# A two-layer image kernel: attention tables and mixing put into one block, four tiles for x, and layer 1's first loads moved beside it

## The chip, the cores and the metric

The kernel runs on one core of one Trainium2 chip. The metric is device time in microseconds. TensorE is written PE (its weight loads PEld), VectorE DVE, ScalarE ACT, GpSimd POOL and SyncE SP.

## The reference

x is 2 images of 384 channels, 128 by 128 pixels, fp32. Layer 0 is channel attention, layer 1 a filter in the frequency domain with a gated convolution. Each is added to its input.

```python
def layer0(x):                       # x = x + layer0(gn(x)); gn is GroupNorm, 32 groups
    qkv = dwconv3x3(einsum('bchw,oc->bohw', x, w_qkv), w_dw)
    q, k, v = split(qkv, 3)          # 8 heads of 48 channels, n = 128*128 pixels
    q, k = l2norm(q), l2norm(k)      # over the pixels
    attn = einsum('bhcn,bhdn->bhcd', q, k) * temperature      # 48 x 48 a head
    out = 0
    for kk, a in zip([24, 32, 36, 38], [a1, a2, a3, a4]):
        out += a * einsum('bhcd,bhdn->bhcn', topk_softmax(attn, kk), v)
    return einsum('bchw,oc->bohw', out, w_proj)

def layer1(x):                       # x = x + layer1(gn(x))
    t = einsum('bchw,oc->bohw', x, w_in)
    t = irfft2(rfft2(t in 8x8 blocks) * fft_filter)
    t = dwconv3x3(t, w_dw)
    x1, x2 = halves(t)
    return einsum('bchw,oc->bohw', gelu(x1) * x2, w_out)
```

## The kernel before, in words

The program is a row of blocks. Every engine ends a block before any of them begins the next. Within a block each engine has a queue of its own in the order of the code, and engines wait for one another by semaphores. Loads and stores are issued on SP's queue, the stores of x1 on ACT's. A chunk is 8 rows of the image, 1024 pixels of all 384 channels as three groups of 128 (`T` = 3), 16 chunks an image (`C`), 32 in all. A loop `over_chunks` writes out the first and last two chunks of an image and puts pairs between them into a hardware loop.

1. **Statistics** of x for the first GroupNorm, on DVE, straight from loads of two chunks (`st_x`).
2. **Attention**: projection to q, k and v, the 3x3 convolutions, the Gram matrices of q and k in SBUF (`gram`, the products of two heads together, 96 by 96) and the sums of squares; v goes to memory (`v_scratch`).
3. **Tables**. From `squares` come the scales `rn` of q and k (one number a channel, channels on the partitions). The 48 by 48 logits want the two heads of a pair at partitions 0 and 64, the q scale on the partitions and the k scale along the columns. So `gram` and `rn` are written to memory (`gram_scratch`, `norm_scratch`) and read back in the new layout as `qk`, `qn` and `kn`. DVE makes the logits, takes 40 largest values in five rounds of `max` and four of `match_replace`, ACT the exponentials, DVE the four masked softmaxes and their sum `mixed`. TensorE multiplies it with `w_proj` (`wp`), once for each pair of heads and image, ACT copies the result (`mt`), and it is written to memory (`mix_scratch`).
4. **Mixing**. The matrix is read back (`mix`) and split in two parts for fp32r matmuls, `mix_high` and `mix_low` (three matmuls high x high, low x high, high x low stand for one in fp32). For every chunk: load v (`vs`), DVE casts it to `v_high`, POOL subtracts to get `v_low`, TensorE makes 54 matmuls of 512 columns into two PSUM tiles in turn (`up`), DVE adds x (`p_x`, two tiles) in place, takes `bn_stats` for the second GroupNorm, and ACT issues the store of x1 (`x_scratch`). At the end come the coefficients `gn1` of both images (`norm_coefficients`).
5. **Layer 1**. Its weights are loaded, `w_in` is split, POOL clears the window `f_u` and the tile `f_xr`, the first chunk of x1 is loaded (`f_xw`, one tile), normalised and cast by ACT, split by POOL, and then come 17 slots an image in a hand-written schedule (`over_slots`), each with 8 blocks of projection, transform and filter, the convolutions, the gate and the output projection.

What makes SP wait for tiles in the mixing block is this (`after` is a wait, `load_v` stands ahead of it):

```python
after(sp, counted, (i - 1) * T)
after(sp, x1_stored[s], (b * C + c - s) * 8)
sp.dma_start(xs[:, s], xv[b][:, :, bass.ds(c * CW, CW)]).then_inc(x_loaded[s], 16)
```

## Time and profile before

| | |
|---|---|
| Time, median of 3 runs | 4116.1 us (4114.63 to 4116.62) |
| Profiled execution: its time, its span | 4122.65 us, 4120.8 us |
| Granted TensorE clock, mean over the span | 0.952 |
| Busy: PE, DVE, POOL, ACT | 84%, 83%, 72%, 66% |
| Moved by DMA | 499.72 MB, mean 121 GB/s |

Durations are read from the profiled execution. Its span begins with the first instruction and ends with the last; the time of the run lies 1.85 us above it. The rows give times from the span's start. A busy PE is not one at its peak, since matmuls are pipelined.

### The profile page before, as it was taken

The numbers are of one execution on the slowest core, as the hardware profiler recorded it, in microseconds if no ns is written. First come the engines' busy times: TensorE is split into PE (matmuls) and PEld (weight loads), VectorE is DVE, ScalarE is ACT, GpSimd is POOL, SyncE is SP. The second block draws the span as 40 slices with busy tenths as digits, with TensorE's granted clock in tenths as the row PEclk, the third lists the DMA queues.
The fourth block names the chain that finished last, engine by engine and source line by source line (L and its number), as shares of the span: only waits on it lengthen the run. The fifth ranks groups of instructions, "written<-read, shape, count | busy, mean of one in ns | idle before, by whom it ended". The sixth has DMA issues, their size and how long they took to land. (4 is left out here: it accounts for less than half of the span.)

```text
span 4120.8 us, 58266 instructions
## 1 busy us (share of the span) xinstructions
PE 3477.8 (84%) x18270; PEld 2784.9 (68%) x18270; DVE 3434.0 (83%) x3518; ACT 2706.3 (66%) x3890; POOL 2955.6 (72%) x1312
## 2 busy tenths in 40 slices
PE   0199999999969999999997189895899998999997
PEld 0188787788758778788785067774776675766664
DVE  7699999999978999999998456665488888688888
ACT  0088988988867988898987100000678777777775
POOL 0288998989977988998987045453577777677775
PEclk9999999999979999999998589997899999999998
DMA  8412122122111122122111188885233333333332
GB/s 355 183 68 77 59 75 75 60 71 78 62 52 61 66 70 77 60 74 77 59 59 46 52 299 314 330 313 220 91 126 133 134 126 125 109 122 135 137 123 96
DMA packets 202221, 499.72 MB, mean 121 GB/s; under 512 B 18612, under 2 KB 97348, under 8 KB 195780
## 3 DMA queue, kind: packets, MB, share of 16 engines
q1 hardware_dynamic: 189252, 447.49, 29.8%
q10 hardware_dynamic: 12800, 50.33, 3.1%
q8 instruction: 62, 1.02, 0.1%
q14 instruction: 107, 0.88, 0.1%
HBM read 307.16 MB, written 152.87 MB: 112 GB/s over the span
## 5 line engine op out<-in xcount | busy, mean ns | idle before, releaser
L761 DVE SCALAR_TENSOR_TENSOR banks<-u,taps,banks 128x1024 f32<-128x1024 f32 (+2 forms) x1428 | 1694.1, 1223 | 72.8 <-ACT banks L564 52.6
L695 POOL TENSOR_TENSOR pool_y<-pool_y,product 128x1024 f32<-128x1024 f32 (+1 forms) x544 | 1281.5, 2356 | 193.9 <-ACT product L564 112.7
L450 PE MATMUL banks<-x_high,wq_high 128*128 128x512 f32 x1728 | 729.2, 422 | 29.8 <-POOL x_low L678 29.8
L1465 POOL TENSOR_TENSOR f_y<-f_y,f_product 128x1024 f32<-128x1024 f32 (+1 forms) x272 | 617.7, 2271 | 188.4 <-ACT f_product L1384 161.7
L564 ACT ACTIVATE product<-u,taps 128x1024 f32<-128x1024 f32 (+1 forms) x680 | 747.5, 1127 | 5.4 <-POOL pool_y L695 3.9
L450 PE MATMUL banks<-x_high,wq_low 128*128 128x512 f32 x1728 | 686.5, 397 | 0.0
L450 PE MATMUL banks<-x_low,wq_high 128*128 128x512 f32 x1728 | 685.7, 397 | 0.0
L1524 DVE SCALAR_TENSOR_TENSOR banks<-f_u,taps,banks 128x1024 f32<-128x1024 f32 (+1 forms) x510 | 626.5, 1228 | 8.9 <-ACT banks L1384 1.2
L552 ACT COPY u<-banks 128x512 f32<-128x512 f32 x576 | 348.8, 606 | 186.7 <-PE banks L450 186.7
L1045 POOL TENSOR_TENSOR v_low<-vs,v_high 128x1024 fp32r<-128x1024 f32 x96 | 228.0, 2403 | 334.7 <-DVE v_high L1060 334.7
L450 PEld LDWEIGHTS banks<-x_high,wq_high 128*128 128x128 f32 x1728 | 329.7, 191 | 87.8 <-issue 29.9
L450 PEld LDWEIGHTS banks<-x_low,wq_high 128*128 128x128 f32 x1728 | 327.1, 189 | 80.3
L450 PEld LDWEIGHTS banks<-x_high,wq_low 128*128 128x128 f32 x1728 | 329.6, 191 | 57.6
L466 PEld LDWEIGHTS banks<-u,lead_diag 128*128 128x128 f32 x2580 | 322.1, 191 | 58.0 <-ACT lead_y L614 23.6
L1290 PE MATMUL banks<-wi_high,f_high 128*128 128x384 f32 x768 | 337.3, 439 | 23.0 <-POOL f_low L1453 22.6
L1453 POOL TENSOR_TENSOR f_low<-f_xw,f_high 128x1024 fp32r<-128x1024 f32 x96 | 238.6, 2486 | 164.0 <-ACT f_high L1354 164.0
L466 PE MATMUL banks<-u,lead_diag 128*128 128x128 f32 x2580 | 334.6, 276 | 17.5 <-ACT lead_y L614 9.6
L478 PE MATMUL banks<-identity,y 128*128 128x128 f32 x1536 | 247.7, 284 | 108.8 <-DVE y L761 58.7
L173 ACT ACT_TABLE_LOAD x2 | 2.6, 1283 | 500.1 <-DVE gn_var L153 499.3
L1513 DVE TENSOR_TENSOR spectra<-banks,filt_sb 128x384 f32<-128x384 f32 x256 | 141.3, 552 | 224.0 <-PE banks L1305 198.6
L695 POOL TENSOR_TENSOR lead_y<-lead_y,product 128x1024 f32<-128x1024 f32 (+1 forms) x136 | 312.1, 2295 | 20.1 <-POOL pool_y L695 2.1
L1384 ACT ACTIVATE f_product<-f_u,taps 128x1024 f32<-128x1024 f32 (+1 forms) x272 | 295.9, 1105 | 0.1
(128 smaller groups left out, 6930.6 us busy)
## 6 DMA issues: line engine op xcount, KB each, us to landing
st_x<-in_x SPq DMA_DIRECT2D x16, 3072.0 KB, 10.0
a_x<-in_x SPq DMA_DIRECT2D x32, 1536.0 KB, 7.0
vs<-v_scratch SPq DMA_DIRECT2D x32, 1536.0 KB, 12.2
p_x<-in_x SPq DMA_DIRECT2D x32, 1536.0 KB, 8.5
x_scratch<-p_x ACTq DMA_DIRECT2D x32, 1536.0 KB, 10.2
f_xw<-x_scratch SPq DMA_DIRECT2D x32, 1536.0 KB, 6.6
f_xr<-x_scratch SPq DMA_DIRECT2D x30, 1536.0 KB, 6.7
out<-f_xr SPq DMA_DIRECT2D x30, 1536.0 KB, 5.6
```

The costliest lines, as they stand in the source:

```text
L450: last = nc.tensor.matmul(up[h], w[:, k, t * P:(t + 1) * P], xp[:, s, k, h * HALF:(h + 1) * HALF], start=(k == 0 and i == 0), stop=(k == T ...
L466: last = nc.tensor.matmul(lead_ps, lead_diag[:, tap, :], u[:, LEAD, r + tap // 3, tap % 3:tap % 3 + W], start=(tap == LEAD_TAPS[0]), stop= ...
L478: last = nc.tensor.transpose(turned[:, at * P:(at + 1) * P], y[:, d % 2, r * W:(r + 1) * W], identity[:])
L552: nc.scalar.copy(u[:, t, 2 + h * R // 2:2 + (h + 1) * R // 2, 1:1 + W], rows).then_inc(u_written, 1)
L564: return nc.scalar.activation(image(to, r0, r1), shifted(t, tap, r0, r1), ACT.Copy, scale=taps[:, t, tap:tap + 1])
L695: nc.gpsimd.tensor_tensor(to, to, product[:, ADDED.index((e, i)) % PRODUCTS, 0:r1 * W], ALU.add).then_inc(pooled, 1)
L761: nc.vector.scalar_tensor_tensor(image(to, r0, r1), shifted(t, tap, r0, r1), taps[:, t, tap:tap + 1], image(acc[d % 2], r0, r1), ALU.mult, ...
L1290: last = nc.tensor.matmul(s1_ps[j % 2], xp[:, odd, t, j * P:(j + 1) * P], w[:, t, :], start=(t == 0 and i == 0), stop=(t == T - 1 and i == 2))
L1384: return nc.scalar.activation(rows_of(to, rows), shifted(t, s, tap, rows), ACT.Copy, scale=taps[:, t, tap:tap + 1])
L1453: nc.gpsimd.tensor_tensor(in_blocks(x_low[:, s, t, :]), blocked(xw[:, t, :]), in_blocks(x_high[:, s, t, :]).bitcast(F32), ALU.subtract).th ...
L1465: nc.gpsimd.tensor_tensor(to, to, product[:, i % PRODUCTS, 0:height(c) * W], ALU.add).then_inc(pooled, 1)
L1524: nc.vector.scalar_tensor_tensor(rows_of(to, rows), shifted(t, s, tap, rows), taps[:, t, tap:tap + 1], rows_of(acc, rows), ALU.mult, ALU.a ...
```

## The change

The edits, in the order of the program:

- **Start.** `temperature` and `a1` to `a4` are loaded in the statistics block, on SP ahead of the loads of x.
- **One block for tables and mixing.** Its first part moves no table through memory. POOL builds selection matrices `sel` (parts of the identity, for the six places `MEET` at which a group of 128 channels meets a pair of heads). TensorE multiplies: `sel` by `gram` puts the second head of a pair at partition 64, `sel` by `rn` spreads the q scales (`qn_ps`), ones by diagonals of the k scales (`k_diag`, made by DVE) spread these along the columns (`kn_ps`). All four are plain fp32 matmuls. The masked softmaxes are computed over all heads at once instead of one by one. `mixed` is placed in `placed` (DVE the even heads, ACT the odd ones), and 12 matmuls with `wp` give the mixing matrix in PSUM, in the layout that mixing wants; ACT copies its high part from there and DVE subtracts for the low part.
- **Loads beside the tables.** Layer 1's weights, and v and x of the first chunks, are loaded in this block; `w_in` is split in it by ACT and POOL.
- **Mixing.** Four tiles for x (`XS` = 4, `over_quads`); v and x are loaded two chunks ahead; ACT casts v in place of DVE, three casts a chunk, one chunk ahead of the store in its queue.
- **Coefficients.** `norm_coefficients` is cut into steps. Image 0's run in chunks 0 to 3 of image 1 (`gn1a`), image 1's in the first slot of layer 1 (`gn1b`).
- **Into layer 1.** The tiles `loaded`, `high`, `low` and `xs` live through both blocks. Behind the last chunks SP loads chunks 0 and 1 of x1, ACT normalises and casts chunk 0 and POOL splits it, all in the mixing block. Layer 1 clears only the edges of `f_u` and a strip of `xr`, has two tiles for x1 in place of `f_xw`, and takes `xr`, `y` and `aside` from `xs`. Its slots are otherwise the same.

```diff
@@ statistics block
+                    for s in range(2):
+                        sp.dma_start(temp[s * SLOT:(s + 1) * SLOT], tv[s].to_broadcast([SLOT, PAIRS])).then_inc(consts_loaded, 16)
+                    for i, a in enumerate((a1, a2, a3, a4)):
+                        sp.dma_start(gains[:, i:i + 1], a.rearrange("(a b) -> a b", a=1).to_broadcast([P, 1])
+                                     ).then_inc(consts_loaded, 16)
@@ tables, SyncE
-                    for b in range(B):
-                        sp.dma_start(gram_d[b].rearrange("r i j -> i r j"), ...
-                    sp.wait_ge(t_back, 16 * B)
-                    sp.wait_ge(t_moved, 16 * B)
...
+                for c in range(2):
+                    load_v(0, c, c)
+                    load_x(0, c, c)
+                def chunk(b, c, s):
+                    i = b * C + c
+                    sp.wait_ge(v_split, (i + 1) * T)
+                    new, place = chunk_after(b, c, 2), (s + 2) % XS
+                    if not new:
+                        sp.dma_start(loaded[:, s % 2], x1_d[0][:, :, bass.ds((c + 2 - C) * CW, CW)]
+                                     ).then_inc(x_loaded[s % 2], 16)
+                        return
+                    load_v(*new, s % 2)
...
+                        sp.wait_ge(counted, (i - 1) * T)
+                        sp.wait_ge(x1_stored[place], (i - 2 - place) * (16 // XS) + 16)
+                    load_x(*new, place)
@@ tables, TensorE
+                for b in range(B):
+                    nc.tensor.matmul(gram_ps[b], sel[0:2 * HC, 0, :], gram[0:2 * HC, b, :],
+                                     start=True, stop=True).then_inc(t_gram, 1)
...
+                        last = nc.tensor.matmul(qn_ps[:, r * B:(r + 1) * B], sel[:, q, :], by_tile[:, MEET[q][0], :],
...
+                        last = nc.tensor.matmul(kn_ps[b][:, t * P:(t + 1) * P], ones[:], k_diag[:, b * T + t, :],
...
+                            last = nc.tensor.matmul(mix_ps[b][t], placed[:, b, q, :], wp[:, MEET[q][1], :],
@@ mixing, ScalarE
+                def cast(b, c, s):
+                    i = b * C + c
+                    act.wait_ge(v_loaded[s % 2], (i - s % 2) * 8 + 16)
+                    after(act, mixed_ready, (i - 1) * T)
+                    for k in range(T):
+                        nc.scalar.copy(high[:, s % 2, k], loaded[:, s % 2, k]).then_inc(v_cast, 1)
+                def chunk(b, c, s):
+                    i = b * C + c
+                    new = chunk_after(b, c, 1)
+                    if new:
+                        cast(*new, (s + 1) % XS)
...
+                    act.wait_ge(x1_ready, (i + 1) * T)
+                    act.dma_start(x1_d[b][:, :, bass.ds(c * CW, CW)], xs[:, s]).then_inc(x1_stored[s], 16)
@@ layer 1, GpSimd
-                nc.gpsimd.memset(u[:], 0.0).then_inc(f_cleared, 1)
-                nc.gpsimd.memset(xr[:], 0.0).then_inc(f_cleared, 1)
+                        nc.gpsimd.memset(u[:, s, :, 2:UR, edge:edge + 1], 0.0).then_inc(f_cleared, 1)
+                nc.gpsimd.memset(xr[:, 0, :, 0:W], 0.0).then_inc(f_cleared, 1)
```

How this stands on the queues, at three places. First SP, from the last table to the loads of the first mixing chunks. Before (one `mix_scratch` store for each half of each result):

```order
L864 DMA mix_scratch<-mt 48x384 x16
L791 UNCONDITIONAL_BRANCH
L978 UNCONDITIONAL_BRANCH
L981 DMA mix<-mix_scratch 128x3x384 x2
L986 DMA vs<-v_scratch 128x3x1024 x2
L1002 DMA p_x<-in_x 128x3x1024
L986 DMA vs<-v_scratch 128x3x1024
L1002 DMA p_x<-in_x 128x3x1024
```

And in the changed program, from the end of the weight loads (`wp` is w_proj, `loaded` is v here):

```order
L930 DMA forward<-in_forward 128x128
L930 DMA inverse<-in_inverse 128x128
L934 DMA wp<-in_wproj 48x4x384 x2
L937 DMA loaded<-v_scratch 128x3x1024
L941 DMA p_x<-in_x 128x3x1024
L937 DMA loaded<-v_scratch 128x3x1024
L941 DMA p_x<-in_x 128x3x1024
```

The round trip of the matrix is gone, and the loads of v and x come right behind the weights, ahead of all the table work of the other engines.

Second ACT, from the last exponentials into mixing. Before, the copies of the result and then stores of x1 only:

```order
L873 ACT_TABLE_LOAD
L873 ACTIVATE expd<-logits,lowered 128x48 x8
L877 COPY mt<-banks 128x384 x8
L791 UNCONDITIONAL_BRANCH
L1025 UNCONDITIONAL_BRANCH
L1031 DMA x_scratch<-p_x 384x1x1024 x2
```

In the changed program, with the first casts of v, the placing, and then cast and store in turn:

```order
L1043 ACTIVATE expd<-logits,lowered 128x48 x8
L1051 CAST high<-loaded 128x1024 x3
L1059 COPY placed<-mixed 48x2x48 x2
L1059 COPY placed<-mixed 48x2x16
L1059 COPY placed<-mixed 48x2x32
L1059 COPY placed<-mixed 48x2x48
L1065 CAST mix_high<-banks 128x384 x6
L1051 CAST high<-loaded 128x1024 x3
L1086 DMA x_scratch<-p_x 384x1x1024
```

The casts of a chunk stand ahead of the store of the chunk before it.

Third ACT, from the end of mixing into layer 1. Before:

```order
L1031 DMA x_scratch<-p_x 384x1x1024 x2
L173 ACT_TABLE_LOAD
L173 ACTIVATE gn_dev<-gn_var 128x2
L951 UNCONDITIONAL_BRANCH
L1337 UNCONDITIONAL_BRANCH
L1340 COPY filt_sb<-banks 128x384
L1347 ACTIVATE f_xw<-f_xw,gn 128x1024
L1354 CAST f_high<-f_xw 128x8x8x16
L1347 ACTIVATE f_xw<-f_xw,gn 128x1024
```

In the changed program:

```order
L1051 CAST high<-loaded 128x1024 x3
L1086 DMA x_scratch<-p_x 384x1x1024
L1078 ACTIVATE loaded<-loaded,gn 128x1024
L1081 CAST high<-loaded 128x8x8x16
L1078 ACTIVATE loaded<-loaded,gn 128x1024
L1081 CAST high<-loaded 128x8x8x16
L1078 ACTIVATE loaded<-loaded,gn 128x1024
L1081 CAST high<-loaded 128x8x8x16
L1086 DMA x_scratch<-p_x 384x1x1024
L834 UNCONDITIONAL_BRANCH
L1449 UNCONDITIONAL_BRANCH
L1472 COPY pixels<-banks 128x384
```

Normalising and casting of layer 1's chunk 0 moved from behind the change of block to the place ahead of the last store; the copy of the filter and the square root of the coefficients (L173) are no longer between.

## Rows read from the trace of the kernel before

**Rows 1.** Windows: length; busy PE, PEld, DVE, ACT, POOL; clock, DMA share, GB/s.

```profile
2279.78:2380.66 100.88, 8.38 (x16) 4.41 (x17) 40.52 (x202) 7.24 (x18) 8.59 (x4) 0.53 0.26 83
2380.66:2845.31 464.65, 417.83 (x1728) 339.26 (x1728) 285.65 (x315) 0.00 (x0) 219.36 (x93) 0.94 0.84 312
2845.31:2888.69 43.38, 2.98 (x7) 1.53 (x7) 15.75 (x20) 8.63 (x9) 19.63 (x6) 0.54 0.27 98
```

**Rows 2.** Waits in the table stage: us in total, times, longest.

```profile
DVE scaled L920 <- DMA kn<-norm_scratch: 31.3, 1, 31.3
...
PE banks L1017 <- POOL v_low L1045: 24.2, 1, 24.2
```

**Rows 3.** Windows inside mixing, same columns as rows 1.

```profile
2516.00:2544.00 28.00, 28.00 (x125) 23.19 (x124) 19.46 (x21) 0.00 (x0) 16.34 (x7) 1.00 0.75 258
2504.00:2516.00 12.00, 9.67 (x33) 7.82 (x34) 7.84 (x10) 0.00 (x0) 0.73 (x1) 0.72 1.02 418
...
2780.00:2820.00 40.00, 32.14 (x128) 25.64 (x127) 23.11 (x26) 0.00 (x0) 18.44 (x8) 0.91 0.92 352
```

**Rows 4.** Instruction groups of mixing: count | busy, mean ns | idle before, releaser.

```profile
L1017 PE MATMUL banks<-v_high,mix_high 128*128 128x512 f32 x576 | 235.4, 409 | 71.0 <-DVE p_x L1073 46.7 <-POOL v_low L1045 24.2
...
L1045 POOL TENSOR_TENSOR v_low<-vs,v_high 128x1024 fp32r<-128x1024 f32 x95 | 225.7, 2404 | 232.5 <-DVE v_high L1060 232.5
L1073 DVE TENSOR_TENSOR p_x<-banks,p_x 128x1024 f32<-128x1024 f32 x96 | 117.2, 1221 | 172.5 <-PE banks L1017 86.7 <-DMA p_x<-in_x 85.8
...
L1060 DVE CAST v_high<-vs 128x3072 fp32r<-128x3072 f32 x31 | 54.4, 1756 | 1.9 <-DMA vs<-v_scratch 1.9
```

**Rows 5.** The page's DMA issues: KB each, median us from issue to landing.

```profile
vs<-v_scratch SPq DMA_DIRECT2D x32, 1536.0 KB, 12.2
...
x_scratch<-p_x ACTq DMA_DIRECT2D x32, 1536.0 KB, 10.2
```

**Rows 6.** Timeline of the table stage, SP: start, us, instruction.

```profile
2283.79 0.67 SPq L834 DMA_DIRECT2D temp<-in_temperature  x1
...
2285.81 2.03 SPq L836 DMA_DIRECT2D gains<-in_a  x4
```

**Rows 7.** Timeline of the table stage, DVE and PE.

```profile
2280.47 1.34 DVE L904 MEMSET wp<- 128x1536 f32 x1 [0.69 <-PEq L259]
...
2283.45 0.37 DVE L907 TENSOR_REDUCE rn<-squares 128x12 f32<-128x204 f32 x1
...
2285.18 0.17 DVE L914 TENSOR_TENSOR rn<-nt 128x12 f32<-128x12 f32 x1
...
2317.25 1.81 DVE L921 TENSOR_SCALAR logits<-scaled,qn,temp 128x48 f32<-128x48 f32 x8
...
2330.35 0.17 DVE L930 TENSOR_SCALAR lowered<-tops 128x8 f32<-128x8 f32 x1
...
2348.09 8.38 PE L885 MATMUL banks<-wp,diag 128*128 128x384 f32 x16 [68.89 <-DVEq L948]
```

**Rows 8.** Instruction groups of the table stage on DVE.

```profile
L936 DVE TENSOR_REDUCE sums<-masked 128x32 f32<-128x1536 f32 x1 | 1.8, 1753 | 0.0
...
L920 DVE TENSOR_TENSOR scaled<-qk,kn 128x384 f32<-128x384 f32 x1 | 0.6, 560 | 31.3 <-DMA kn<-norm_scratch 31.3
```

**Rows 9.** Timeline of the seam between mixing and layer 1.

```profile
2845.08 0.39 PE L1017 MATMUL banks<-v_low,mix_high 128*128 128x512 f32 x1
...
2846.77 1.29 DVE L1077 BATCH_NORM_STATS2 p_partials<-p_x 128x6 f32<-128x512 f32 x2
...
2859.70 6.60 POOL L1445 MEMSET f_u<- 128x7800 f32 x1 [27.16 <-POOLq L951]
...
2880.39 1.04 ACT L1354 CAST f_high<-f_xw 128x1024 fp32r<-128x1024 f32 x1
...
2888.69 0.66 PE L1290 MATMUL banks<-wi_high,f_high 128*128 128x384 f32 x1 [21.51 <-POOL f_low L1453]
```

**Rows 10.** Waits in layer 1's steady part, ACT for its chunk.

```profile
ACT f_xw L1347 <- DMA f_xw<-x_scratch: 2.0, 1, 2.0
```

More of the change, by code:

```diff
@@ new lines, in norm_coefficients, with then_wait @@
+    dev = ctx.enter_context(nc.sbuf_tensor(f"{name}_dev", [P, images], F32))
+    var = ctx.enter_context(nc.sbuf_tensor(f"{name}_var", [P, images], F32))
+    std = ctx.enter_context(nc.sbuf_tensor(f"{name}_std", [P, images], F32))
+    tmp = ctx.enter_context(nc.sbuf_tensor(f"{name}_tmp", [P, images], F32))
+    mean, scale, shift = (out[:, first:first + images, i] for i in range(3))
+    averages = psum[:, 0:2 * images].rearrange("p (b s) -> p b s", b=images)
+    count = [0]
+    def then_wait(dve, instruction):
+        count[0] += 1
+        instruction.then_inc(step, 1)
+        dve.wait_ge(step, count[0])
@@ L200, in two_layers @@
         squares = keep("squares", [P, B, KT, C + 1])
+        temp, gains = keep("temp", [P, PAIRS]), keep("gains", [P, len(TOPK)])
         with ExitStack() as ctx:
@@ new lines, in _ @@
+                cast(0, 0, 0)
+                act.wait_ge(t_placed_zero, 1)
+                act.wait_ge(t_mixed, 1)
+                for q, (t, r) in enumerate(MEET):
+                    for s, lane, first, n in pieces(q):
+                        if s == 1:
+                            last = nc.scalar.copy(placed[SLOT:SLOT + HC, :, q, first:first + n],
+                                                  mixed[SLOT:SLOT + HC, r::PAIRS, lane:lane + n])
+                last.then_inc(t_placed, 1)
@@ new lines, in _ @@
+                dve.wait_ge(t_mixed, 1)
+                dve.wait_ge(t_placed_zero, 1)
+                for q, (t, r) in enumerate(MEET):
+                    for s, lane, first, n in pieces(q):
+                        if s == 0:
+                            last = nc.vector.tensor_copy(placed[0:HC, :, q, first:first + n], mixed[0:HC, r::PAIRS, lane:lane + n])
+                last.then_inc(t_placed, 1)
+                for b in range(B):
+                    for t in range(T):
+                        dve.wait_ge(mix_kept, b * T + t + 1)
+                        nc.vector.tensor_tensor(mix_low[:, b, t], mix_ps[b][t], mix_high[:, b, t].bitcast(F32),
+                                                ALU.subtract).then_inc(mix_split, 1)
```

630 lines of the change are left out of this document (333 added, 297 removed).

## The prediction

> **What bounds the kernel now.** I read the page for the shape of the run, then cut it into stages by windows, then read each stage that the change touches by its waits, its instructions and its timeline. The page's slices show two holes in TensorE's work, and the windows give their edges [rows 1]: a table stage of 100.9 us in which TensorE is busy for 8.4 us, the mixing stage of 464.7 us in which it is busy for 417.8, and a seam of 43.4 us up to the first matmul of layer 1 in which it is busy for 3.0. The attention before them and layer 1 after them keep their order of work, so the sum is made over these three stretches and the start.
>
> In the table stage no engine is the bound; a chain is. The longest waits are VectorE's for the last table row that came back from memory, 31.3 us, and later TensorE's 24.2 us for the first split of v [rows 2], which had waited for a mixing matrix that was written to memory and read again.
>
> In the mixing stage one chunk is 54 matmuls of 512 columns. At the full clock 125 of them started in 28.0 us [rows 3], 0.224 us each; with the joints between chunks I take 12.2 us a chunk, 390 us for 32. The stage took 465. TensorE waited 46.7 us for VectorE's add into p_x [rows 4], which leaves 28 us for its lower clock (the granted clock is 0.94 over the stage [rows 1], a mixture of 2.4 and 1.2 GHz, and 0.72 in 12 us with such waits [rows 3]). And VectorE was late because x was: 85.8 us of its idle time ended with a load of p_x [rows 4]. With two tiles, x of chunk i is asked for only when chunk i-2 has been stored, and a store lands 10.2 us after its issue [rows 5]; the v load stands behind that wait on SyncE's queue. The DMA engines are not full: 0.84 of them, 312 GB/s [rows 1]. But they are near it.
>
> **The change, part by part.**
>
> *Start.* Six tiny loads (temperature, gains) now stand on SyncE ahead of the first load of x. Issuing two took 0.67 and 0.62 us and four took 2.03 [rows 6]: **+3.3 us**, as the first stage waits for its loads. Bounds: 0 if the first wait hides them, 5 if their 4-byte pieces delay the loads too.
>
> *Table stage.* (a) VectorE's four memsets go to GpSimd: 2283.45 - 2280.47 = 3.0 us [rows 7], so the scales are there at 2282.4 instead of 2285.35. GpSimd meanwhile builds the selection tables, one memset and ten copies of 128x16 to 128x48, which I put at 3.3 us: ready at 2283.8. Between scales and logits stood 31.9 us of DMA (2285.35 to 2317.25). Now there are six diagonals on VectorE (1.9 us) beside two fp32 matmuls of 384 columns, then 24 passes for both sets of scales. The nearest row is 16 passes of 384 columns in 8.38 us, 0.52 each [rows 7]. So the two cost about 2.6, and the 24 passes, of 2 and of 128 columns, lie between 0 and 12.6; I take 0.23 each, 5.5, as the stream is a third as long or less. Then two pairs of multiplications: the logits start at 2293.9, **23.4 us earlier** (bounds 19 and 28). (b) The rounds of max and replace stay (2317.25 to 2330.35 with the logits). (c) From there to TensorE it was 17.7 us [rows 7]. The 64 small operations become 12 of 128x384, between 0.46 (960 elements a us and a little) and the 0.56 of [rows 8], plus a second reduction at 1.75 [rows 8], four copies (0.5), the placing on VectorE and ScalarE side by side (1.6) and the same reciprocal and gains as now (about 1.0): 5.5 + 3.5 + 0.5 + 1.6 + 1.0 and a us of handovers, 13.1: **4.6 us earlier** (3 to 6). The exponentials are now computed under the rounds. (d) From the product to the first mixing matmul it was 2380.66 - 2348.09 = 32.6 us. Now twelve products instead of eight, the first eight at today's 8.38 for 16 passes [rows 7], the added four at the warmed end of that row, between 0.5 and 1.05 each, 0.65 taken: 8.4 + 2.6 = 11.0, and a copy and a subtraction after the last (1.3): 12.3, **20.3 us earlier** (18 to 22). Chunk 0 is loaded, cast and split by then, under the rounds. Sum 48.3, so the stage is 52.6 us long (46 to 60).
>
> What is placed under that cover: layer 1's weight loads, the first two chunks, GpSimd's four memsets (its rows run at about 0.85 us for 1000 elements, 6.60 for 7800 [rows 9]) and the splits. GpSimd's list is about 3.3 + 0.2 + 1.3 + 1.3 + 0.9 + 2.7 + 7.2 = 17 us plus waits for the weights and for ScalarE's cast, against 50: hidden. Without cover the split of chunk 0 would cost 7.2.
>
> *Mixing stage.* The cast of v moves from VectorE (1.76 us a chunk [rows 4]) to ScalarE, three casts at 1.04 [rows 9]. Behind them ScalarE's queue holds the store, which waits for VectorE. Let M be the end of chunk i on TensorE. The adds are done at M+1.5, the store is issued by M+2.1, the cast of chunk i+2 begins there, and GpSimd's three subtractions at 2.40 [rows 4] end near M+10.5. TensorE wants them at M+12.2. So neither engine is late, by 1.7 us. v of chunk i+2 is asked for at the end of the split of chunk i, 16 us before its cast; it takes 12.2 now [rows 5]. x is asked for after the store of chunk i-2, about two chunks and more ahead of its add. The wait for x therefore goes, and with it TensorE's wait and most of its low clock.
>
> What is late next is the sum of transfers: 3 x 1536 KB = 4.72 MB a chunk [rows 5], which at 12.2 us is 387 GB/s. A stretch of 12 us in which the queues are full carries 418 GB/s; the best 40 us of the stage carried 352 with its gaps [rows 3]. 4.72 MB at 418 is 11.3 us: TensorE stays the bound, narrowly. I allow 14 us over the stage for chunks where v is late, between 0 (nothing late) and 47 (today's waits stay): 404 us, **60.7 us less**.
>
> The Trainium skill speaks against this step: DMA: Bandwidth & Descriptors, Where 436 GB/s comes from, says that for transfers between HBM and SBUF the HBM side, about 358 GB/s for a core, is what binds. The full stretch of this trace lies above it, at 418. By the page's figure a chunk would be 13.2 us and the stage about 422, an estimate; I go by the rows.
>
> *Seam.* Now, the last bn_stats ends 2.7 us after TensorE (2845.3 to 2848.0), then come aggregation, weight loads, memsets of 6.6 and 5.2 us, the first x1 chunk, its normalising and splitting, until 2888.69 [rows 9]. Afterwards image 0's coefficients are computed in chunks 1,0 to 1,3, chunk 0 of layer 1 is loaded two chunks ahead and normalised and split under the last chunk: ScalarE begins at M+2.1, has three pairs, each a little over twice the cast's 1.04 [rows 9], GpSimd ends near M+12, before VectorE's last statistics at M+12.2+2.7. Left are those 2.7, the change of block (0.69 us at the start of the table stage [rows 7]) and five short memsets with their handover (an estimate, 1.4): 4.8 us instead of 43.4, **38.6 less** (35 to 40). Image 1's coefficients run in slot 0 of layer 1, where VectorE is idle for most of the time. The second tile for x1 is worth nothing in the steady part, where all waits for such a load sum to 2.0 us in 1160 [rows 10].
>
> Sum: +3.3 - 48.3 - 60.7 - 38.6 = -144.3. The profiled execution took 4122.65 us for its span of 4120.8: 3978.3. The median of the runs is 4116.1, 6.5 less: **3972 us**.
>
> **Rivals.** *Transfers become the bound of mixing* (0.22). For it: the need is 387 GB/s and the best long window is 352 [rows 3]. Against it: that window's gaps come from an empty queue, which deeper loading fills. At 352 a chunk is 13.4 us, the stage 429: 25 more, 3997. The page's rule above would be this case, with 422. *The loads stay as slow as now* (0.08): the rate stays near 312 because v is still asked for only two chunks ahead, and the 60.7 us do not come: 4033. *The table chain is longer* (0.08): 24 passes at 0.52 and slow small copies on GpSimd give 8 to 12 us more, 3982; this lies near the likeliest. *Slower than before* (0.02): the serial path through ScalarE and GpSimd. If a subtraction took x us, two chunks need 12.2 + 3.1 + 3x; below x = 3.0 TensorE hides it. To eat the 84 us that the other parts save, a chunk would have to take 17.1 us, x = 6.3; the row has 2.40 and nothing near that.
>
> **How the numbers follow.** The likeliest (0.60) has its own range, 3956 to 3984: the mixing bounds 390 to 412 and the table bounds. The range for 8 in 10 takes in the transfer case and leaves out the slow loads: 3950 to 4003. A measurement of this kernel tells about 0.2% from no change. Every case but the last is far beyond that: faster 0.97, same 0.01, slower 0.02.
>
> **What would show it.** Table stage: first mixing matmul about 52.6 us after the last gram add, and the logits about 14 us after it. Mixing: about 404 us, VectorE's wait for p_x gone, granted clock near 1.0, mean rate near 370 to 385 GB/s. If TensorE waits there for low or VectorE for v, the rivals hold. Seam: about 5 us. I am wrong if transfers with stores among them do not hold 387 GB/s, if the split is late by more than its 1.7 us, or if layer 1 does not keep its 1232 us.

## The result and the profile after

The changed kernel took 3970.3 us (median of 4 runs, 3966.1 to 3972.1) against 4116.4 (4 runs, 4114.6 to 4119.7): a ratio of 0.9643, 95% interval 0.9626 to 0.9659. The time had been put at 3972, and the range at 3950 to 4003. The profiled execution after took 3966.1 us, 4.2 below its median, and that of before 4122.7, 6.3 above. So the profiles differ by 156.6 us where the medians differ by 146.1; the sum of the prediction was made against the profile, and its parts are held against the profile here.

Read [rows 1] again, with the edges of the new stages. The rows are the start with the attention, the table stage, the mixing, the seam and layer 1:

```profile
core 0: us, PE busy (x) PEld busy (x) DVE busy (x) ACT busy (x) POOL busy (x), PEclk, DMA share, GB/s
0.00:2284.62 2284.62, 1911.36 (x11352) 1609.05 (x11352) 2125.81 (x1916) 1792.57 (x2688) 1834.16 (x809) 0.97 0.23 84
2284.62:2333.92 49.30, 19.57 (x55) 12.61 (x55) 35.87 (x165) 13.48 (x31) 15.14 (x19) 0.60 0.65 226
2333.92:2730.02 396.10, 396.10 (x1732) 324.88 (x1732) 245.05 (x299) 99.02 (x101) 229.07 (x96) 1.00 0.95 362
2730.02:2733.56 3.54, 0.17 (x1) 0.00 (x0) 2.51 (x3) 0.00 (x0) 0.50 (x5) 0.95 0.23 93
2733.56:3964.20 1230.64, 1130.15 (x5172) 825.78 (x5172) 970.73 (x1080) 896.89 (x1176) 870.51 (x402) 0.98 0.32 122
```

| part | before | predicted | after | moved | predicted move |
|---|---|---|---|---|---|
| start and attention, to the last gram add | 2279.8 | 2283.1 | 2284.6 | +4.8 | +3.3 |
| table stage, to the first mixing matmul | 100.9 | 52.6 | 49.3 | -51.6 | -48.3 |
| mixing | 464.7 | 404 | 396.1 | -68.6 | -60.7 |
| seam, to the first matmul of layer 1 | 43.4 | 4.8 | 3.5 | -39.8 | -38.6 |
| layer 1 | 1232.1 | the same | 1230.6 | -1.5 | 0 |

In the mixing TensorE is busy for the whole of 396.1 us at a granted clock of 1.00. Against [rows 2, 4] the waits of that stage show no DMA at all, and TensorE is in none of the long ones. VectorE now waits for TensorE, and ScalarE and GpSimd for the engine before them in the ring (engine, its line, what it waited for: us in total, times, the longest):

```profile
ACT high L1051 <- DVE p_x L1206: 236.2, 25, 12.5
POOL low L1112 <- ACT high L1051: 184.8, 31, 25.2
DVE p_x L1206 <- PE banks L1016: 139.6, 92, 4.6
```

The groups of 200 us of the stage answer [rows 4]; the add into p_x has lost the wait for its load:

```profile
L1112 POOL TENSOR_TENSOR low<-loaded,high 128x1024 fp32r<-128x1024 f32 x49 | 116.9, 2414 | 89.0 <-ACT high L1051 89.0
L1016 PE MATMUL banks<-high,mix_high 128*128 128x512 f32 x291 | 113.1, 389 | 0.0
L1206 DVE TENSOR_TENSOR p_x<-banks,p_x 128x1024 f32<-128x1024 f32 x49 | 60.0, 1224 | 67.6 <-PE banks L1016 66.9 <-DVE gn L165 0.5 <-DVE gn1a_own L141 0.2
L1051 ACT CAST high<-loaded 128x1024 fp32r<-128x1024 f32 x50 | 49.2, 1048 | 149.5 <-DVE p_x L1206 120.6 <-issue 28.9
```

A window of 360 us, in the columns above, answers [rows 3]. The rate is 377 GB/s with a share of 0.99, so the DMA engines are full as well:

```profile
2360.00:2720.00 360.00, 360.00 (x1577) 295.45 (x1576) 226.03 (x278) 87.19 (x90) 207.55 (x87) 1.00 0.99 377
```

And the issues of the three transfers, with the median us to landing, answer [rows 5]. The store takes 12.7 us instead of 10.2, and nobody waits for it:

```profile
loaded<-v_scratch SPq DMA_DIRECT2D x32, 1536.0 KB, 9.6
p_x<-in_x SPq DMA_DIRECT2D x32, 1536.0 KB, 12.8
x_scratch<-p_x ACTq DMA_DIRECT2D x32, 1536.0 KB, 12.7
```

The table stage answers [rows 7, 8] (start us, length, engine, line, what, and in brackets the idle time before it and what ended it):

```profile
2285.71 1.61 POOL L1096 COPY sel<-identity 128x48 f32<-128x48 f32 x10
2287.11 4.03 DVE L1147 TENSOR_SCALAR k_diag<-identity,rn 128x128 f32<-128x128 f32 x6
2287.38 2.93 PE L976 MATMUL banks<-gram,sel 96*128 96x384 f32 x4 [3.35 <-POOL sel L1096]
2290.10 2.56 PE L983 MATMUL banks<-rn,sel 128*128 128x2 f32 x12
2292.52 2.91 PE L990 MATMUL banks<-k_diag,ones 128*128 128x128 f32 x12
2296.25 1.81 DVE L1161 TENSOR_SCALAR logits<-scaled,qn,temp 128x48 f32<-128x48 f32 x8
2318.69 2.75 DVE L1186 TENSOR_REDUCE mixed<-masked 128x384 f32<-128x1536 f32 x1
2322.55 10.21 PE L1002 MATMUL banks<-wp,placed 128*128 128x384 f32 x24 [25.81 <-ACT placed L1059]
2333.92 0.51 PE L1016 MATMUL banks<-high,mix_high 128*128 128x512 f32 x1 [1.16 <-DVE mix_low L1198]
```

The logits start 11.6 us after the last gram add. What stands in that row is not VectorE but TensorE, busy from 2287.38 to 2295.4 with three groups of small matmuls, and it starts only when GpSimd's copies of the selection matrices are done (3.35 us of idle time, ended by sel). The six diagonals took 4.03 us, most of it in the first two, which took 3.07 and 2.92 us (the last two 0.27 each): they end at 2290.2, where GpSimd's zeroing of `wp` and `placed`, two memsets of 1.37 us, ends at 2290.1. And the seam, which answers [rows 9]:

```profile
2731.49 1.29 DVE L1209 BATCH_NORM_STATS2 p_partials<-p_x 128x6 f32<-128x512 f32 x2
2733.06 0.29 POOL L1561 MEMSET f_u<- 128x24 f32 x4 [3.58 <-POOLq L834]
2733.26 0.42 POOL L1563 MEMSET p_x<- 128x384 f32 x1
2733.74 0.69 PE L1400 MATMUL banks<-wi_high,high 128*128 128x384 f32 x1 [3.55 <-POOL p_x L1563]
```

Four memsets of a few columns and one row of 0.42 us are all that is left between the last bn_stats and layer 1.

One thing was not foreseen. The opening stage's first bn_stats starts at 19.84 us instead of 11.75, and its last ends at 158.6 instead of 149.0. The first row is VectorE's first in the kernel before, the second in the kernel after:

```profile
11.75 14.55 DVE L240 BATCH_NORM_STATS2 st_partials<-st_x 128x6 f32<-128x512 f32 x24 [11.75 <-DMA st_x<-in_x]
```

```profile
19.84 7.22 DVE L250 BATCH_NORM_STATS2 st_partials<-st_x 128x6 f32<-128x512 f32 x12 [19.84 <-DMA st_x<-in_x]
```

Issuing the small loads accounts for 3.5 us of it (x is asked for at 5.29 us instead of 1.76). The other 4.6 are in the landing. From 4 to 10 us hardly anything is moved, where the kernel before moves x at the full rate (first row before, second after; length, clock, DMA share, GB/s):

```profile
4.00:10.00 6.00, 1.00 0.99 419
```

```profile
4.00:10.00 6.00, 1.00 0.06 1
```

Yet the last gram add came only 4.8 us later than before.

### The profile page after: what moved, and what is told of

Read it like the earlier page. It is cut to its first block and busy times, and to the rows that moved or that the text cites. A ratio compares the mean times of both kernels' runs of the same rounds, so it can differ in the third digit from the quotient of the medians.

```text
span 3964.2 us, 58128 instructions
## 1 busy us (share of the span) xinstructions
PE 3457.3 (87%) x18310; PEld 2772.3 (70%) x18310; DVE 3380.0 (85%) x3463; ACT 2802.0 (71%) x3995; POOL 2949.4 (74%) x1330
## 5 line engine op out<-in xcount | busy, mean ns | idle before, releaser
L1580 POOL TENSOR_TENSOR p_x<-p_x,f_product 128x1024 f32<-128x1024 f32 (+1 forms) x272 | 616.3, 2266 | 188.9 <-ACT f_product L1492 162.4
L1112 POOL TENSOR_TENSOR low<-loaded,high 128x1024 fp32r<-128x1024 f32 x96 | 228.8, 2413 | 191.0 <-ACT high L1051 191.0
L1568 POOL TENSOR_TENSOR low<-loaded,high 128x1024 fp32r<-128x1024 f32 x93 | 232.0, 2494 | 153.0 <-ACT high L1466 153.0
L1400 PE MATMUL banks<-wi_high,high 128*128 128x384 f32 x768 | 337.4, 439 | 4.6 <-POOL p_x L1563 3.5
L707 POOL TENSOR_TENSOR lead_y<-lead_y,product 128x1024 f32<-128x1024 f32 (+1 forms) x136 | 311.7, 2292 | 20.1 <-POOL pool_y L707 2.1
L1051 ACT CAST high<-loaded 128x1024 fp32r<-128x1024 f32 x96 | 94.4, 1047 | 284.2 <-DVE p_x L1206 236.2
## 6 DMA issues: line engine op xcount, KB each, us to landing
st_x<-in_x SPq DMA_DIRECT2D x16, 3072.0 KB, 10.1
x_scratch<-p_x ACTq DMA_DIRECT2D x32, 1536.0 KB, 12.7
```

Of the source, the lines that this page charges most:

```text
L707: nc.gpsimd.tensor_tensor(to, to, product[:, ADDED.index((e, i)) % PRODUCTS, 0:r1 * W], ALU.add).then_inc(pooled, 1)
L1400: last = nc.tensor.matmul(s1_ps[j % 2], xp[:, odd, t, j * P:(j + 1) * P], w[:, t, :], start=(t == 0 and i == 0), stop=(t == T - 1 and i == 2))
L1568: nc.gpsimd.tensor_tensor(in_blocks(x_low[:, s, t, :]), blocked(loaded[:, s, t, :]), in_blocks(x_high[:, s, t, :]).bitcast(F32), ALU.subtr ...
L1580: nc.gpsimd.tensor_tensor(to, to, product[:, i % PRODUCTS, 0:height(c) * W], ALU.add).then_inc(pooled, 1)
```

## The experiments

Theory: the mixing was slow because of x's two tiles alone; the table and the seam are chains whose steps went; and the small loads delay the start by about 10 us, of which an accident of the execution hid half. Rivals: v asked for earlier and cast on ScalarE carry the gain in the mixing; the transfers are the bound behind it; the late start is the execution's own.

### The small loads

**The changed kernel again**, with no edit.

> The changed kernel once more, unaltered, as the measure for the kernels run beside it. Theory A (the six small loads at the head hold up the first load of x): the first bn_stats of the opening stage starts at 19.8 us again and the stage's last one ends at 158.6 us, since nothing in either hangs on the execution. Rival B (the 8.1 us later start was an accident of that one execution): the first bn_stats starts near 11.8 us, as before the change. Of the rest: the last gram add ended 9.7 - 4.8 = 4.9 us less late than the stage before it. If the attention's length varies from execution to execution, it comes out here elsewhere than 2284.6 us by one or more us; if something in the attention gives the time back, it is 2284.6 +- 0.5. Whole: 3966 to 3972 us.

3970.5 us, ratio 0.9638 (0.9625 to 0.9651). The first bn_stats at 20.07 us, the last at 159.1, the last gram add at 2286.2, the table stage 49.34 us, the mixing 396.3, the seam 3.54. The late start is the kernel's, not the execution's.

**The loads issued last.**

```
-    sp.dma_start(temp[...]) x2; sp.dma_start(gains[...]) x4     # ahead of the loads of x
     over_chunks(sp, PIECES, load)                               # x
+    sp.dma_start(temp[...]) x2; sp.dma_start(gains[...]) x4     # behind them
```

> The six small loads (temperature, gains) are issued after the last load of x of the opening stage instead of ahead of the first. Theory A: the first bn_stats starts at 11.8 us instead of 19.8, the stage's last ends at 149.0 instead of 158.6, and the kernel is faster than the changed one by what the attention does not give back: 4.8 to 9.7 us, 0.12 to 0.24%, so 3961 to 3966 us against 3970. Rival B: no difference of more than 2 us. Rival C (the small loads are only moved to a place where they hold up something else: the barrier at the stage's end waits for them): stage end earlier by less than 5 us.

VectorE's first row in this kernel:

```profile
11.91 7.22 DVE L252 BATCH_NORM_STATS2 st_partials<-st_x 128x6 f32<-128x512 f32 x12 [11.91 <-DMA st_x<-in_x]
```

3961.0 us, ratio 0.9617 (0.9604 to 0.9630), 9.5 us below the changed kernel run beside it; the stage ends at 150.8. The intervals of the two ratios overlap, but the five times of each kernel do not (3958.0 to 3963.1 against 3967.7 to 3970.9), and the start of the first bn_stats (11.9 against 20.1) and the last gram add (2277.4 against 2286.2) say the same. Six loads of 0.5 to 1 KB had cost 8 to 9 us.

**The loads on ScalarE's queue.**

```
-    sp.dma_start(temp[...]) x2; sp.dma_start(gains[...]) x4
+    act.dma_start(temp[...]) x2; act.dma_start(gains[...]) x4   # same time, other queue
```

> The six small loads are issued at the same time as in the changed kernel, but by ScalarE's queue, so that they do not stand ahead of x in SyncE's. Theory A1 (what delays x is the order within one queue: its pieces of 4 bytes are worked off ahead of x): the first bn_stats starts at 11.8 to 13 us, as with the loads moved away. Theory A2 (the pieces occupy the DMA engines, which both queues share): it starts at 16 us or later. Whole: 3961 to 3966 us under A1, 3966 to 3972 under A2.

The same row in this one:

```profile
16.68 7.21 DVE L245 BATCH_NORM_STATS2 st_partials<-st_x 128x6 f32<-128x512 f32 x12 [16.68 <-DMA st_x<-in_x]
```

3966.8 us, ratio 0.9629 (0.9615 to 0.9644). x is asked for at 1.75 us, as before the change, and still arrives 4.8 us later than with the small loads away. The time is that of A2: only the 3.5 us of issuing are a matter of the queue. Its reason, that the pieces keep the DMA engines occupied, is not what the traces show: the engines were busy for a share of 0.06 from 4 to 10 us in the changed kernel, and here for 0.18, at 54 GB/s, from 4 to 8. The large load stands still while the small ones are worked off, and from either queue; what the queues have in common there stays open.

**The kernel before, with this part alone.**

```
+    sp.dma_start(temp[...]) x2; sp.dma_start(gains[...]) x4     # at the head of the program
...
-    the same six loads at the head of the table stage
```

> The kernel before with only this part of the change: the six small loads moved from the head of the table stage to the head of the program. Theory A: the opening stage's last bn_stats ends at 158.6 us instead of 149.0, and the table stage, where these loads lay beside the zeroing and the norms, becomes at most 3 us shorter, so the kernel is slower than before by 2 to 10 us (4118 to 4126 us, 0.05 to 0.24%). Rival B: same as before within 1 us, since the attention takes back what the opening stage lost. Its last gram add ends at 2279.8 + 9.7 = 2289.5 if the attention keeps its time, at 2284.6 if it gives back 4.9 us as in the changed kernel.

4116.8 us, ratio 0.9997 (0.9987 to 1.0006). The opening stage ends at 158.7, 9.7 us late, the table stage takes 93.9 us instead of 100.9, and the mixing 459.2 instead of 464.8. The time is that of rival B, but not for its reason: the attention gives back 1.9 us, while the table stage gives 7.0, where theory A had allowed 3 (VectorE's wait for `kn` falls from 31.3 us to 24.3), and the mixing 5.6, though its code is the same; that part no run explains. In the six profiles of these kernels the attention, whose code is the same, takes 2115.7, 2116.3, 2116.9, 2118.7, 2119.4 and 2120.5 us from its first load to the last gram add. The two ends are the changed kernel's and the kernel before's first profiles: the 4.8 us that seemed to be given back are this scatter. The eight profiles of the runs further down lie between 2117.2 and 2120.7.

### The mixing stage

**The kernel before with four tiles for x.**

```
-    xs = sb("p_x", [P, 2, T, CW])
+    xs = sb("p_x", [P, 4, T, CW])
-    load v(c+1); wait stored(c-2); load x(c)
+    load v(c+2); wait stored(c-2); load x(c+2)
```

> The kernel before with only this part of the change: four tiles for x in the mixing, x and v loaded two chunks ahead; the cast stays on VectorE in one piece, and the stages around it stay. Theory A: the mixing falls from 464.8 us to TensorE's own time, 396 to 404 us, and the whole to 4052 us (4046 to 4060). Rival B (the cast of 1.76 us in front of the sums, or the one-piece cast before GpSimd's three pieces, keeps it longer): 410 to 440 us, the whole 4062 to 4092. If nothing of the gain hangs on the tiles: 4116.

4049.3 us, ratio 0.9832 (0.9816 to 0.9849). The stage as one window (columns as above):

```profile
2377.36:2771.28 393.92, 393.91 (x1728) 325.50 (x1728) 287.61 (x316) 0.00 (x0) 220.59 (x93) 0.99 0.96 365
```

The stage fell from 464.8 us to 393.9 with the cast still on VectorE. All of the gain in this stage, and 2 us more, comes from the tiles and the earlier loads of x. The wait ahead of each load of v is the same as before, so v can be earlier only because the queue does not stand still at x.

**The changed kernel with two tiles.**

```
-    load v(c+2); wait stored(c-2); load x(c+2) -> tile (c+2) % 4
+    load v(c+2); wait stored(c);   load x(c+2) -> tile c % 2
```

> The changed kernel, whose mixing uses only two of the four tiles for x: the load of a chunk's x waits until the sum two chunks before is stored. Everything else, the loads two chunks ahead and the cast on ScalarE among it, stays. Theory A (the 68 us gained in the mixing come from the four tiles): a load of x is issued some 14.8 us after the last sum of two chunks before (2.1 to the store, 12.7 of store), lands 8.5 to 12.8 later, and the last sum of its own chunk comes 6 us after that: 29 to 34 us for two chunks, so the stage takes 455 to 487 us with some of its store and load times shorter for less traffic; I take 465, the time of before, and the whole 4039 us (4025 to 4061). Rival B (the gain comes from v being asked for earlier and cast on ScalarE): the stage stays under 415 us and the whole under 3990.

4056.8 us, ratio 0.9847 (0.9830 to 0.9863); the mixing 485.4 us, within what A gave but 20 above the value taken. The longest wait in 380 us of the stage shows why:

```profile
ACT high L1049 <- DMA loaded<-v_scratch: 284.4, 23, 16.5
```

It is not x that is late but v: SyncE stands at the store of chunk c, and v of chunk c+3 behind it.

**Two tiles, with v ahead of that wait.**

```
+    load v(c+2); wait stored(c-1); load x(c+1) -> tile (c+1) % 2
```

> The kernel with two tiles for x once more, but with SyncE's loads in the order of the kernel before: v of chunk c+2 is asked for ahead of x of chunk c+1, so that v does not stand behind the wait for the store of chunk c-1 of its own turn. Theory A (two tiles cost twice in the run with two: x waits for the store, and v stands behind that wait, 13.3 us of waiting for v in each chunk shown): the mixing falls from 485.4 us to the 465 us (455 to 470) of the kernel before, the whole from 4057 to 4036 us (4026 to 4042). Rival B (the 20 us more than before come from something else in the changed stage, the ScalarE's queue that holds cast and store): 480 to 488 us, the whole 4050 to 4058.

4028.6 us, ratio 0.9774 (0.9757 to 0.9791), the mixing 455.3 us.

```profile
DVE p_x L1202 <- DMA p_x<-in_x: 94.7, 16, 10.4
PE banks L1012 <- DVE p_x L1202: 36.8, 11, 6.0
ACT high L1047 <- DMA loaded<-v_scratch: 10.4, 1, 10.4
```

Now it is x again for which VectorE waits (94.7 us), as in [rows 4], and TensorE waits 36.8 us for VectorE. So 30 of the 89 us by which two tiles were slower came from the order on SyncE, and 59 from the tiles. The rest of the change, on this order, is worth 4 to 9.5 us of the stage (464.8 in the first profile of before, 459.2 in the one with the small loads moved, to 455.3).

**A third of the matmuls left out.**

```
-    for w, v in ((mix_high, high), (mix_low, high), (mix_high, low)):
+    for w, v in ((mix_high, high), (mix_high, low)):
```

> The changed kernel with 36 matmuls a chunk in the mixing instead of 54: the product of the low part of the mixing table with the high part of v is left out, so its sums are a little less exact; every load, cast, subtraction, sum and store stays. TensorE's own time falls from 396 us to 264. It asks what the next bound of the stage is. Theory A (transfers: 4.72 MB a chunk): at 418 GB/s, the most that a stretch of 12 us showed before the change, 11.3 us a chunk, 361 us in all; at 377, the mean of the changed kernel's stage, 12.5 us, no shorter than now, 396 to 401. Rival B (at 358 GB/s, the memory's side by the notes): 13.2 us a chunk, 422 us; the changed kernel's 396 already speaks against it. Rival C (the ring of load, cast, subtraction and the next load of v: 9.6 + 1.05 + 7.2 + about 1 for two chunks, 9.4 us each): 302 us. I take 361 us, the whole 3935 us (3875 to 3970).

3926.5 us, ratio 0.9534 (0.9518 to 0.9549). The mixing took 354.7 us, 11.1 a chunk. 240 us of its middle as a window, and then the longest wait of the same stretch:

```profile
2360.00:2600.00 240.00, 200.40 (x772) 157.02 (x771) 164.61 (x207) 63.38 (x65) 151.21 (x65) 0.91 1.02 419
```

```profile
ACT high L1051 <- DMA loaded<-v_scratch: 174.7, 21, 8.8
```

The rate is 419 GB/s, and now ScalarE waits for v. 4.72 MB at that rate are 11.3 us: theory A. (Over the whole stage the rate is 404 GB/s, and 11.1 us a chunk is less than 11.3 because the first chunks are loaded before it begins.) The ring (302 us) is not the bound. With a third of TensorE's work away only a tenth of the stage's time goes.

**The cast back on VectorE, in three pieces.**

```
-    nc.scalar.copy(high[:, s, k], loaded[:, s, k])          # ScalarE, behind the store
+    nc.vector.tensor_copy(high[:, s, k], loaded[:, s, k])   # VectorE, ahead of the sums
```

> The changed kernel with the cast of v on VectorE again (three pieces of 0.59 us ahead of each chunk's sums) instead of on ScalarE. Theory A (the cast's place is worth nothing once the tiles are there: VectorE has 4.7 us idle in 12.4): mixing 394 to 398 us, the whole 3968 to 3974 us, within 0.1% of the changed kernel. Rival B (the wait for v stands ahead of the sums on VectorE and delays them): mixing 405 us or more, the whole 3979 or more.

3987.0 us, ratio 0.9674 (0.9659 to 0.9689), 13 us above the range of theory A. The table stage took 58.9 us, because the first cast stood behind the mixing table on VectorE and TensorE waited 10.1 us for GpSimd's subtraction after it; and the mixing took 405.3 instead of 396.1. Windows show where (PE busy and matmuls, clock, DMA share, GB/s; a window counts the matmuls that run across its edges too). First the changed kernel, then this one:

```profile
2400.00:2540.00 140.00, 140.00 (x613) 1.00 0.99 382
```

```profile
2400.00:2540.00 140.00, 140.00 (x613) 1.00 1.01 379
2540.00:2620.00 80.00, 75.91 (x324) 0.98 0.94 353
```

In the steady stretch nothing is lost: 613 matmuls in both. In the 80 us after it there are 324 where the changed kernel has 353, which at 0.229 us each is 6.6 us. This is where the steps of image 0's coefficients stand in VectorE's queue, ahead of the casts, and TensorE waits there for VectorE's sums (4.1 us). The other 2.5 us are the start: after its wait of 10.1 us TensorE had a granted clock of 0.52 for 5.5 us. So the wait for v of rival B does not show, and theory A holds for the steady stretch, although the casts are slow there. In 200 us of the stage (the second row gives the shortest, the median and the longest of the casts in ns):

```profile
L1101 POOL TENSOR_TENSOR low<-loaded,high 128x1024 fp32r<-128x1024 f32 x48 | 127.0, 2671 | 76.2 <-DVE high L1190 76.2
```

```profile
L1190 DVE CAST high<-loaded x48: 674/686/2904, 2402.4 to 2594.4; 128x1024 fp32r<-128x1024 f32 x48
```

Of the three casts of a chunk two take 0.68 us and the third 2.90, 1.42 on average. It begins while GpSimd subtracts the first piece, and ends only 0.5 us after that subtraction has ended: it waits for the whole of it. VectorE is busy for 361 us of the 405.

**The same cast in one piece.**

```
-    for k in range(T): nc.vector.tensor_copy(high[:, s, k], loaded[:, s, k]).then_inc(v_cast, 1)
+    nc.vector.tensor_copy(high[:, s], loaded[:, s]).then_inc(v_cast, 1)   # GpSimd waits for all of it
```

> The changed kernel with the cast of v on VectorE, but in one piece of 3072 columns, so that GpSimd's subtractions wait for the whole of it, and with the very first cast put between the first two rounds of the maxima instead of behind the mixing table. Theory A (in the run with three pieces, pieces two and three ran beside GpSimd's subtraction of the piece before and took 1.4 us on average instead of 0.58, and the first cast came 37 us late): the cast takes 1.75 us a chunk as in the kernel before, VectorE is busy 9.4 us of 12.4, the mixing takes 394 to 397 us instead of 405.3, the table stage 50.5 to 52 us instead of 58.9, and the whole is 3971 us (3966 to 3975). Rival B (VectorE itself is too full with the cast, or the wait for v ahead of the sums costs): mixing 402 us or more, the whole 3977 or more.

The subtractions and the casts in 200 us of this kernel's stage, and its steady stretch:

```profile
L1101 POOL TENSOR_TENSOR low<-loaded,high 128x1024 fp32r<-128x1024 f32 x47 | 111.7, 2404 | 91.3 <-DVE high L1157 91.3
L1157 DVE CAST high<-loaded 128x3072 fp32r<-128x3072 f32 x16 | 28.0, 1747 | 0.9 <-PE banks L1016 0.5 <-DVE gn1a_own L141 0.2 <-DVE gn1a_dev L149 0.2
```

```profile
2400.00:2540.00 140.00, 140.00 (x602) 1.00 1.00 375
```

3973.3 us, ratio 0.9642 (0.9626 to 0.9658), the table stage 50.2. The cast is back at 1747 ns for 3072 columns, and GpSimd's subtraction at 2404 ns instead of 2671. So the slow cast came from lying beside GpSimd's subtractions. But the mixing took 403.8 us, not 394 to 397; that is rival B's range, though the time of the whole is theory A's. TensorE stood for 2.6 us of it, all between 2540 and 2620, where the coefficient steps are. Most of the rest is the matmuls' own pace: 602 in the steady 140 us against 613 in the two other kernels, at the same granted clock of 1.00, with no wait; from 2620 on it is the usual pace again (177 in 40 us). No run tells why, and it is not the cast, as the kernel with the slower casts has the usual pace throughout. So the three pieces cost nothing in the steady stretch and some us beside the coefficient steps; their 8.7 us in the table stage are the position of the first cast.

### The seam and the table

**The whole tiles zeroed at the seam again.**

```
-    nc.gpsimd.memset(u[:, s, :, 2:UR, edge:edge + 1], 0.0) x4;  nc.gpsimd.memset(xr[:, 0, :, 0:W], 0.0)
+    nc.gpsimd.memset(u[:, s, :, half of the rows], 0.0) x4;     nc.gpsimd.memset(xr[:], 0.0)
```

> The changed kernel with the whole of the window tile u and of the residual tile zeroed at the seam again, as before the change, instead of only their edges and first row. Theory A: all engines wait for it, and the seam grows from 3.5 to about 15 us: the whole 3982 us (3979 to 3985), 11 to 12 us above the changed kernel. Rival B (GpSimd has time enough beside the seam's norm steps): no more than 2 us.

GpSimd's rows at the seam:

```profile
2736.40 6.72 POOL L1561 MEMSET f_u<- 128x1950 f32 x4 [3.57 <-POOLq L834]
2743.06 5.22 POOL L1564 MEMSET p_x<- 128x6144 f32 x1
```

3982.4 us, ratio 0.9670 (0.9654 to 0.9686); the seam is 14.8 us instead of 3.5. Theory A: nothing covers these 11.3 us.

**Small loads last, and three edits in the table stage.**

```
+    sel[:, 0] zeroed and filled first, sel[:, 1:] after it
-    k_diag: six on VectorE
+    k_diag: three on VectorE, three on ScalarE
-    nc.vector.reduce_sum(mixed, masked "p a n d -> p (n d) a")
+    masked[:, 0:2] += masked[:, 2:4];  mixed = masked[:, 0] + masked[:, 1]
```

> The changed kernel with the six small loads issued after the opening stage's loads of x, and three edits in the table stage: the first selection matrix is built ahead of the other five, so that the gram is moved 1.7 us earlier; three of the six diagonals of k's norms go to ScalarE; and the four masked tables are summed by two additions over 768 and 384 columns instead of one reduction over a stride. Theory A: the table stage falls from 49.3 us by 1.7 to 2 us at its start (what then binds is TensorE's row of small matmuls, 2287.4 to 2295.4) and by 1.3 us in the sum (2.75 to 1.5), to 45.8 to 46.3 us, and the whole is 3957 us (3952 to 3961), of which 9 us are the loads'. Rival B: the start of the stage is bound by the norms' chain on VectorE (2284.9 to 2287.1) and gains under 0.7 us: 47.4 to 48 us.

Its rows that answer the edits:

```profile
2281.92 0.98 ACT L1037 ACTIVATE k_diag<-identity,rn 128x128 f32<-128x128 f32 x3 [1.22 <-DVE rn L1152]
2281.92 3.22 DVE L1158 TENSOR_SCALAR k_diag<-identity,rn 128x128 f32<-128x128 f32 x3
2287.13 2.62 POOL L1115 TENSOR_TENSOR wi_low<-p_x,wi_high 128x1152 fp32r<-128x1152 f32 x1 [2.07 <-ACT wi_high L1046]
2289.00 2.29 DVE L1172 TENSOR_SCALAR logits<-scaled,qn,temp 128x48 f32<-128x48 f32 x8
2311.92 0.96 DVE L1197 TENSOR_TENSOR masked<-masked 128x768 f32<-128x768 f32 x1
2312.91 0.56 DVE L1198 TENSOR_TENSOR mixed<-masked 128x384 f32<-128x384 f32 x1
```

3959.5 us, ratio 0.9612 (0.9599 to 0.9625), the lowest of all; but against the kernel with the small loads alone (0.9617) the runs do not tell it apart. The table stage took 47.0 us instead of 49.3: the sum 1.5 instead of 2.75, and the logits 10.1 us after the gram instead of 11.6, between what A and B gave. ScalarE's three diagonals took 0.98 us; VectorE's three took 3.22 and the logits 2.29 instead of 1.81. Both stand beside GpSimd again. Two of the three diagonals end at 2284.6 to 2284.7, just after its memsets of `wp` and `placed` (2284.56), and the third is done at 2285.14, by when TensorE is not yet waiting for it. Of the eight instructions of the logits (shortest, median, longest)

```profile
L1172 DVE TENSOR_SCALAR logits<-scaled,qn,temp x8: 296/298/786, 2289.0 to 2291.0; 128x48 f32<-128x48 f32 x8
```

the first took 786 ns. It began at 2289.00, during GpSimd's subtraction for `w_in` (2287.13 to 2289.75), and ended at 2289.79. In the changed kernel that subtraction is over 0.25 us before the logits begin, and all eight take 0.30. So half a us of the gain was lost to an instruction that the shorter chain had moved beside GpSimd.

## Why the prediction was right, and where a term was off

*The bound.* Right: the mixing was bound by x's two tiles, and four of them took away the wait and the low clock. Undone they cost 89 us of the stage (59 with v in its old order); done alone they give 71.

*The sum.* Its closeness is in part luck. The medians moved by 146.1 us against 144.3 predicted, but the two profiles, against which the sum was made, by 156.6. Against them the parts are off by +1.5, -3.3, -7.9, -1.2 and -1.5 us: the three large ones were priced too dear, the start too cheap. The profile of before was 6.3 us above its median and that of after 4.2 below, and that took away most of the error.

*The size of the mixing.* Predicted 404 = 390 for TensorE and 14 for late chunks; it was 396.1 = 396.1 and 0. I had taken 12.2 us a chunk from 125 matmuls in 28.0 us, but such a count takes in those that run across the window's edges; it is 12.38, 0.229 us a matmul. The 14 us for late chunks were not needed: no wait for the split or for v shows, so the margin of 1.7 us held.

*The cast on ScalarE.* The kernel before with four tiles did as well without its move (393.9). In one piece on VectorE it costs nothing that the runs tell (3973.3 us against 3970.3). What the move spares is casts on VectorE beside GpSimd's subtractions, and a VectorE that is late in the chunks with the coefficient steps.

*The rival of the transfers.* It did not come, but stood close. The stage needed 381 GB/s and the queues carry 419: 11.3 us a chunk against TensorE's 12.38. The rule of the Trainium skill that I had weighed (DMA: Bandwidth & Descriptors, Where 436 GB/s comes from: the HBM side binds near 358 GB/s for a core) would have given 422 us, an estimate (it is rival B of the run with a third of the matmuls left out). This case does not bear it out: the stage took 396, and the 419 GB/s over 240 us, with stores among the loads, lie above it. The same page's table of measurements (section Measured), for one core with its neighbour idle, reaches 425 GB/s, and the 419 of this trace are near that.

*The table stage.* 49.3 instead of 52.6, from errors of both signs. The memset and the ten copies for `sel` took 0.74 + 1.61 = 2.35 us, not 3.3; the 24 small passes 2.56 + 2.91, as taken (5.5); the diagonals 4.03, not 1.9, the first two of which ended only with the memsets that the change had moved to GpSimd, though behind TensorE's row this cost nothing; the strided sum 2.75, not 1.75, most of which the placing gave back (0.9, not 1.6). The logits came 11.6 us after the last gram add instead of 14, and the product and split took 2333.92 - 2322.55 = 11.4 us instead of 12.3. No run puts the two round trips through memory back, so that the stage became shorter by their going is read from the rows: the waits for `kn` (31.3 us) and for the matrix are gone.

*The seam.* 3.5 instead of 4.8: the change of block and the small memsets took 1.0 us, not 2.1. Of the 39.8 us gained, a run shows 11.3, the zeroing of whole tiles; for the coefficients, the weights and the first chunk of x1 the rows alone speak.

*The start.* This is the step that failed: "+3.3 us, as the first stage waits for its loads", bounds 0 to 5. The stage was 9.7 us late, outside the bounds. I had priced the issuing of the six loads (3.5 us, and 3.3 taken), and left 1.7 us for what their pieces of 4 bytes do to the load behind them; that took another 4.6 to its first bn_stats. The attention's scatter, 4.8 us between those two executions, hid half of that in the first pair of profiles.

## What to carry to other kernels

When an engine waits for an add that waits for a load that waits for a store, count the tiles in that ring before moving any work: two more tiles were worth 59 to 71 us here, the cast's new engine nothing that the runs tell against the cast in one piece. On a queue that serves two streams, the load that must not be late stands ahead of the wait of the other. Small loads belong behind the large ones that the first work waits for, not ahead of them; and where only the edge of a tile has to be zero, zero the edge. A mean over instructions can hide one that waits: look at the longest before calling all of them slow.

## What the runs showed of the hardware

Six loads of 0.5 to 1 KB ahead of one of 3 MB delayed the start of the work on it by 8.1 us, and from another queue still by 4.8, with the DMA engines nearly idle meanwhile (share 0.06 from 4 to 10 us, and 0.18 from 4 to 8).

A VectorE cast of 1024 columns took 0.68 us, but 2.90 when it began during a subtraction of 2.4 us on GpSimd; the subtractions around it went from 2404 to 2671 ns on average. The Trainium skill (SBUF — State Buffer, SBUF: two separate sides) has VectorE, in some of its modes, and GpSimd share one pair of ports as a lock: whichever starts first has it for the whole instruction, and the other waits. The rows agree: the third cast ends 0.5 us after the subtraction, and in one piece, with no subtraction beside it, the cast takes 1747 ns for 3072 columns.

At a granted clock of 1.00 the matmuls of 512 columns did not always have the same pace: 1728 in 393.9 us in the kernel before with four tiles (0.228 us each), 0.229 in the changed kernel, and 602 instead of 613 in 140 us with the cast in one piece. In the kernel with the small loads on ScalarE's queue the pace changed in the middle of the stage, from 178 to 173 in 40 us, and the stage took 399.4 us; no run here says why.

Loads and stores together ran at 419 GB/s for 240 us.
